# Eight row products on GpSimd, their sums on ScalarE, and a bank order without padding, in a four-layer graph network

**Profiler page.** How to read it: one execution, slowest core, us unless ns; L and a number is a source line. 1 busy time by engine, 2 the same in 40 slices (tenths; PEclk the granted TensorE clock), 3 DMA queues, 4 the chain that set the end, 5 groups by cost and what they waited for, 6 DMA issues and landing times.

```text
span 254.9 us, 4023 instructions; the slowest of 8 cores (252.2 to 254.9 us)
## 1 busy us (share of the span) xinstructions
PE 244.6 (96%) x1562; PEld 222.1 (87%) x1562; DVE 160.9 (63%) x419; ACT 82.1 (32%) x172; POOL 29.9 (12%) x38
## 2 busy tenths in 40 slices
PE   8999999999999999959999999999999999899993
PEld 7689999878999988838999999978889888799992
DVE  2649878889998899796761697985045211233344
ACT  4669313347224311334531050112056123220000
POOL 0000000000000000312442200527400000000220
PEclk9998899999999999997999999999999999999999
DMA  6999999700032000000000000000000000000112
GB/s 141 300 242 369 297 310 342 243 17 3 1 82 68 18 3 0 0 0 0 3 1 3 0 0 3 0 3 0 0 0 3 0 0 3 0 3 0 44 42 82
DMA packets 9555, 16.71 MB, mean 66 GB/s; under 512 B 960, under 2 KB 4416, under 8 KB 9536
## 3 DMA queue, kind: packets, MB, share of 16 engines
q1 hardware_dynamic: 9536, 16.46, 21.2%
HBM read 15.41 MB, written 1.05 MB: 65 GB/s over the span
## 4 chain that ended last, share of the span: by engine, by line
PE 66%; DVE 15%; DMA 7%; SPq 5%; ACT 3%; issue 2%; DVEq 0%; ACTq 0%
PE banks L456 56%; DMA xres<-x_dram 7%; SPq L417 3%; PE banks L601 3%; PE banks L600 3%; PE banks L679 3%; DVE stats L998 2%; DVE slab L966 2%; DVE P_lo L944 1%; DVE Q_lo L946 1%; DVE xres L1030 1%; DVE stage L1100 1%; PE banks L654 1%; DVE W_hi L1210 1%; DVE stage L1259 1%
## 5 line engine op out<-in xcount | busy, mean ns | idle before, releaser
L456 PE MATMUL banks<-A_hi,slab 128*128 128x512 f32 x128 | 39.9, 391 | 0.1
L456 PEld LDWEIGHTS banks<-A_hi,slab 128*128 128x128 f32 x128 | 24.0, 188 | 5.4 <-DVE slab L944 0.3
L456 PE MATMUL banks<-A_lo,slab 128*128 128x512 f32 x64 | 24.9, 389 | 0.0
L771 ACT ACTIVATE std<-mv,eps 128x2 f32<-128x2 f32 (+2 forms) x24 | 7.1, 296 | 53.7 <-DVE mv L1008 53.7
L456 PE MATMUL banks<-slab,A_hi 128*128 128x256 f32 x128 | 23.1, 283 | 0.0
L1421 POOL TENSOR_SCALAR stage<-stage,negm,rstd 128x512 f32<-128x512 f32 x8 | 7.6, 953 | 121.8 <-DVE rstd L1023 121.8
L1421 POOL TENSOR_SCALAR xres<-ytmp,negm,rstd 128x256 f32<-128x256 f32 x14 | 10.7, 774 | 86.1 <-DVE rstd L1023 86.1
L944 DVE TENSOR_TENSOR slab<-ytmp,slab 128x512 fp32r<-128x512 f32 x8 | 5.5, 693 | 23.2 <-ACT slab L926 23.2
L456 PEld LDWEIGHTS banks<-slab,A_hi 128*128 128x128 f32 x128 | 20.0, 192 | 0.0
L513 PE MATMUL banks<-P_hi,A_hi 128*128 128x258 f32 x64 | 18.9, 295 | 0.0
L515 PE MATMUL banks<-P_hi,A_lo 128*128 128x258 f32 x64 | 18.8, 294 | 0.0
(11 more groups left out here) (157 smaller groups left out, 661.5 us busy)
## 6 DMA issues: line engine op xcount, KB each, us to landing
A_raw<-adjT_dram SPq DMA_DIRECT2D x16, 256.0 KB, 10.4
slab_raw<-adj_dram SPq DMA_DIRECT2D x8, 512.0 KB, 17.1
W_raw<-weights_dram SPq DMA_DIRECT2D x10, 256.0 KB, 13.7
xres<-x_dram SPq DMA_DIRECT2D x1, 1024.0 KB, 19.0
xT_raw<-xT_dram SPq DMA_DIRECT2D x3, 256.0 KB, 5.5
out_dram<-xres SPq DMA_DIRECT2D x3, 256.0 KB, 2.6
rows_sb<-rows_dram SPq DMA_DIRECT2D x1, 640.0 KB, 12.9
ytmp<-diag_dram SPq DMA_DIRECT2D x1, 512.0 KB, 13.5
```

Source lines behind the costliest of these rows:

```text
L456: mm = nc.tensor.matmul(o, s, v, start=(start and i == 0), stop=(stop and i == len(passes) - 1), skip_group_check=True)
L771: nc.scalar.activation(std[:, i:i + len(norm[1])], v, ACT.Sqrt, bias=eps[:]).then_inc(std_ready.sem, std_ready.one(norm))
```

**Starting point.**

| | before |
|---|---|
| median of 3 runs | 254.99 us |
| the profiled execution, its own time | 256.77 us |
| its span on the slowest core (core 0) | 254.9 us |
| spans of the 8 cores | 252.2 to 254.9 us |
| granted clock of the 8 cores, mean | 0.982 to 0.990 |
| TensorE busy (PE) | 244.6 us, 96% |
| VectorE busy (DVE) | 160.9 us, 63% |
| ScalarE busy (ACT) | 82.1 us, 32% |
| GpSimd busy (POOL) | 29.9 us, 12% |

**Reference program.**

```python
def hypergraph_conv(x, adj, W, b):
    H = (adj != 0).astype(x.dtype)
    w = adj.reshape(N, -1)[:, :C]                 # the adjacency's first row
    xw = jnp.einsum('ncd,hd->nch', x, W)
    Dn = jnp.einsum('nce,ne->nc', H, w)           # the sums this change is about
    Dn = jnp.where(Dn > 0, 1.0 / Dn, 0.0)
    Be = H.sum(axis=1)
    Be = jnp.where(Be > 0, 1.0 / Be, 0.0)
    m = Be[:, :, None] * jnp.einsum('nce,nch->neh', H, xw)
    return Dn[:, :, None] * jnp.einsum('nce,neh->nch', H, m) + b

# layer 2
h = layer_norm(relu(hypergraph_conv(x, adj, W1, b1)), gamma, beta)
x = layernorm(x + hypergraph_conv(h, adj, W2, b2) + x)
# layer 3: three graph convolutions adj @ (x @ W) + b, relu after the first two
```

**Change tried.**

`node_weight` on VectorE goes. GpSimd multiplies row tile n of H by the weights' row into a buffer (all 8 products stand at the head of its program, ahead of its first norm), and ScalarE adds a product up with an Identity activation that accumulates into `dn[:, n]`, in place. The products use two halves of `stage` for n below 4, and then the first two chunks of W_hi and W_lo by turns. ScalarE's eight sums are put at four places of its program; on VectorE `weights_of_nodes(1)` moves to step 4. And the six `None` entries that filled up the bank order ahead of layer 3's third product are gone, so the jobs A3 and L3 lie in other banks and wait for other jobs.

```diff
@@ -125,7 +125,6 @@
     job(*(("A2", g) for g in PAIRS))
     job(*(("X2", h, f) for h in range(2) for f in range(FC)))
 
-    taken += [None] * (-len(taken) % 8)
     job(*(("A3", g) for g in PAIRS))
     job(*(("L3", g) for g in PAIRS[:-1]), *(("L3 tile", t) for t in LAST))
     return taken, ended
@@ -212,6 +211,8 @@
         with nc.sbuf_tensor("beta_b", [P, HALF], F32) as beta_b:
             pass
         ht = sb("ht", HT_SLOTS * HALF, F32R)
+        with nc.sbuf_tensor("W_hi_raw", [P, WCH * HALF], F32) as W_hi_raw:
+            pass
         W_hi = sb("W_hi", WCH * HALF, F32R)
         with nc.sbuf_tensor("W_raw", [P, WCH * HALF], F32) as W_raw:
             pass
@@ -286,7 +287,7 @@
         w_hi_done, w_split = sem("w_hi_done"), sem("w_split")
         const_in, rows_in, const_made, beta_made = (sem(n) for n in ("const_in", "rows_in", "const_made", "beta_made"))
         x_in, diag_in, diag_added, diag_back, stored = (sem(n) for n in ("x_in", "diag_in", "diag_added", "diag_back", "stored"))
-        wrow_in, dn_made = sem("wrow_in"), sem("dn_made")
+        wrow_in, product_made, dn_made = (sem(n) for n in ("wrow_in", "product_made", "dn_made"))
         xt_first_in, first_hi, first_split = (sem(n) for n in ("xt_first_in", "first_hi", "first_split"))
         dve_step, warm_made = sem("dve_step"), sem("warm_made")
 
@@ -336,6 +337,13 @@
 
         def adj_chunk(t, h, m):
             return t[:, N * m + HALF * h:N * m + HALF * (h + 1)]
+
+        def node_products(n):
+
+            if n < 4:
+                return stage[:, N * (n % 2):N * (n % 2 + 1)]
+            t = (W_raw, W_hi_raw)[n % 2 == 0]
+            return t[:, W_L0 * HALF:W_L0 * HALF + N]
 
         def diagonal(t, h):
 
@@ -870,9 +878,16 @@
                         src = psum((kind, e // 2))[:, F * (e % 2):F * (e % 2 + 1)]
                     hi((kind, e), Q_hi[:, F * e:F * (e + 1)], src, be[:, e:e + 1])
 
+            def node_weight(n):
+                act.wait_ge(product_made, n + 1)
+                nc.scalar.activation(node_products(n), node_products(n), ACT.Identity, accum_out=dn[:, n:n + 1]).then_inc(dn_made, 1)
+
             edges("T")
+            for n in range(3):
+                node_weight(n)
             for f in range(FC):
                 hi_job(("Z", 0, f), fmajor(P_hi, 0, f))
+            node_weight(3)
             for s in range(STEPS):
                 if s == EARLY_H:
                     hi_job(("Z", 1, 0), fmajor(P_hi, 1, 0))
@@ -886,6 +901,11 @@
                     nc.scalar.activation(slot(s % SLOTS), slot(s % SLOTS), ACT.Relu).then_inc(relu_ready.sem, relu_ready.one(("h", s)))
                 if s == 0:
                     root(("h", (0,)))
+                    node_weight(4)
+                    node_weight(5)
+                if s == EARLY_H:
+                    node_weight(6)
+                    node_weight(7)
                 if EARLY_H <= s - 1 < NT:
                     root(("h", (s - 1,)))
                 if 0 <= s - Y_LAG < NT and (s - Y_LAG) % 2:
@@ -1198,19 +1218,6 @@
             for c in range(NT // 2):
                 make_ht(c)
 
-            def node_weight(n):
-
-                if n == 0:
-                    dve.wait_ge(wrow_in, 16)
-                else:
-                    dve.wait_ge(dn_made, n)
-                if n == 4:
-                    dve.wait_ge(bank_done.sem, bank_done.at(("Z", 0, 1)))
-                junk = stage[:, N:2 * N] if n < 4 else W_hi[:, W_L0 * HALF:W_L0 * HALF + N]
-                nc.vector.scalar_tensor_tensor(out=junk, in0=slab[:, N * n:N * (n + 1)].bitcast(F32), scalar=1.0, in1=ytmp[:],
-                                               op0=ALU.mult, op1=ALU.mult, accum_out=dn[:, n:n + 1]).then_inc(dn_made, 1)
-
-            node_weight(0)
 
             def lo_edge(kind, e, src):
                 lo((kind, e), tile_(Q_hi, e), tile_(Q_lo, e), src, be[:, e:e + 1])
@@ -1228,8 +1235,6 @@
                 lo_edge("T", e, psum(("T", e))[:, 0:F])
             for c in HT_ORDER[HT_AHEAD:]:
                 make_ht(c)
-                if c - HT_AHEAD < 3:
-                    node_weight(c - HT_AHEAD + 1)
 
             def edges2():
                 for e in range(NT):
@@ -1248,8 +1253,6 @@
             for f in range(FC):
                 lo_job(("Z", 0, f), fmajor(P_hi, 0, f), fmajor(P_lo, 0, f))
             weights_of_nodes(0)
-            node_weight(4)
-            node_weight(5)
             split_weight(W_BETA[0])
 
             def rows_sum(t):
@@ -1293,16 +1296,15 @@
             moments(("h", (0,)))
             invert(("h", (0,)))
             split_weight(W_BETA[1])
-            node_weight(6)
             rows_sum(1)
             rows_gather(1)
             moments(("h", (1,)))
             invert(("h", (1,)))
             lo_job(("Z", 1, 0), fmajor(P_hi, 1, 0), fmajor(P_lo, 1, 0))
             lo_job(("Z", 1, 1), fmajor(P_hi, 1, 1), fmajor(P_lo, 1, 1))
-            node_weight(7)
-            weights_of_nodes(1)
             for s in range(EARLY_H, STEPS):
+                if s == 4:
+                    weights_of_nodes(1)
                 rows_step(s)
 
             for h in range(2):
@@ -1424,6 +1426,20 @@
             def apply_tiles(norm):
                 apply(norm, [ytmp[:, F * (t % 4):F * (t % 4 + 1)] for t in norm[1]], [xres[:, F * t:F * (t + 1)] for t in norm[1]])
 
+            pool.wait_ge(wrow_in, 16)
+            for n in range(NT):
+                pool.wait_ge(h_made.sem, h_made.at(n))
+                if n == 0:
+                    pool.wait_ge(bank_done.sem, bank_done.at(("beta", 0)))
+                elif n in (2, 3):
+                    pool.wait_ge(dn_made, n - 1)
+                elif n == 4:
+                    pool.wait_ge(bank_done.sem, bank_done.at(("Z", 0, 1)))
+                elif n == 5:
+                    pool.wait_ge(ht_used.sem, ht_used.at(HT_AHEAD - 1))
+                elif n > 5:
+                    pool.wait_ge(dn_made, n - 1)
+                nc.gpsimd.tensor_tensor(node_products(n), slab[:, N * n:N * (n + 1)].bitcast(F32), ytmp[:], ALU.mult).then_inc(product_made, 1)
             for s in range(STEPS):
                 if 1 <= s <= NT:
                     apply(("h", (s - 1,)), [slot((s - 1) % SLOTS)], [slot((s - 1) % SLOTS)])
```

**After the run.** The edit cost 1.2% of the run time.

The changed kernel takes 258.69 us (median of 4 runs, 257.98 to 258.88); the kernel before took 255.0 us beside it. The ratio is 1.012, with a 95% interval of 1.0089 to 1.015: slower by about 3.1 us. (Ratios here compare undisturbed runs alone and are not the quotient of the two medians, so they can differ a little from it.)

What follows compares the result with a forecast made beforehand. The prediction took TensorE (96% busy) to bound the kernel nearly everywhere, waiting on VectorE where the change acts. Its terms summed as 255.0 - 1.2 - 0.2 - 0.9 = 252.7 us, range 251.0 to 255.0.

Steps and rivals of the forecast that it cites:

- The cost of the moved work: Products on GpSimd at about 2.6 us each and ScalarE's sums at about 1.1 us, in place of VectorE's 1.22 us sums.
- Products 0 to 3 end near 97 us, so the first scaled sum starts near 100 us.: VectorE, freed of four sums (4.9 us) from 96 to 115 us, starts the first scaled sum there, not at 101.4.
- The way to slower: GpSimd's products take 4.2 us each beside busy VectorE, TensorE stands some 6 us longer, about 260 us; chance of slower 0.10.
- The transpose and y(0) wait for GpSimd's and ScalarE's order: Tile 0's norm, behind the products, delays the transpose 0.6 to 2.5 us; sums 6 and 7 precede its hi before y(0).
- the 1.2 us forecast: Gain at the start of y(0): near 113.8 us instead of 114.98, 1.2 us won, not 3.25.
- The clock: The dip behind the wait ahead of y(0), worth up to 1.7 us, likely stays; 0.2 us allowed as gain.
- The bank order: In layer 3 the second A3 job no longer waits for the last split of X2: 0.9 us won.

**Why the prediction was wrong.**

The main cause of the slowdown: while GpSimd multiplies row tiles of H (the products that the change put there), VectorE's plain comparisons (128x512, float32, SBUF to SBUF, one input tensor) stand still. Four of them, which make H transposed for the second half of Z (T multiplied by H), took 2.52 to 2.63 us instead of 0.42 us, each until 0.3 us after the end of a product. VectorE works in program order, so it came to the lo part of Z, which h(0) needs, only at 100.71 us, and TensorE stood for 3.98 us ahead of h(0). With those comparisons written in the accumulating form (0.67 to 0.69 us beside the same products), that wait was gone and the time went from 258.69 to 253.42 us (ratios to before 1.012 and 0.9913). This agrees with the Trainium skill, page SBUF — State Buffer, section "Who interferes with whom": a VectorE instruction in a 2-port mode, which `tensor_scalar` can enter but not in its accumulating form, and one of GpSimd lock each other out for the whole instruction.

Point by point:

- *The cost of the moved work.* I put a product on GpSimd at 2.6 us and its sum on ScalarE at 1.1 us. Measured: 2.40 to 2.59 us, 2.95 us for the first product, and 1.04 to 1.06 us for a sum. Right.
- *"Products 0 to 3 end near 97 us, so the first scaled sum starts near 100 us."* This is the step that failed (the scaled sum is VectorE's first use of the finished sums, on h(0)). The products ended earlier, at 95.5 us, and the fourth sum at 97.0 us, but the scaled sum started at 104.45 us. I took VectorE to be free once its own sums were gone, and never asked what its other instructions do beside a busy GpSimd. TensorE's way from Z to h(0) grew from 10.22 to 14.37 us on core 0.
- *The way to slower.* I saw a conflict of the two engines, but with the roles exchanged: GpSimd would be the one to wait, at 4.2 us a product. Its longest product took 2.95 us; VectorE paid instead. The 260 us named for it is near what was measured, by another mechanism: luck. The 4.2 us rested on a GpSimd norm of 2.21 us, and that looks like the same exclusion with the roles exchanged. The other seven norms of this shape took 0.77 to 0.78 us; this one ran from 104.57 us beside VectorE's instructions with two inputs in SBUF, node sum 6 among them (row below). On core 3 VectorE paid in part: the norm took 1.08 us and the node sum 1.62 instead of 1.22 us. This is read from the rows of the kernel before, and no run tried it.
- *The transpose and y(0) wait for GpSimd's and ScalarE's order.* I forecast that the transpose waits for the norm behind eight products, and y(0) for two of ScalarE's sums. Right, but hidden behind the larger wait: TensorE stood for 1.86 us ahead of y(0), where VectorE had waited for the transpose's hi behind sums 6 and 7. With the comparisons in the accumulating form the wait ahead of the transpose came into view, 2.29 us, within the 0.6 to 2.5 us forecast. From Z to y(0) that kernel gained 0.2 us, not the 1.2 us forecast. Two instructions of four elements, which took 0.86 and 2.10 us beside products 4 and 5 instead of 0.15 and 0.16 us, made the first scaled sum late. That this is what ate the forecast gain is read from the rows; no run changed these two alone. With the norm of tile 0 put ahead of product 6 and sums 6 and 7 a step later as well, Z to y(0) was 2.2 us shorter than before. But the moved sums cost 1.31 us one step later, and the time was 252.76 us, ratio 0.9892, which is not clear of the 253.42 us without the move.
- *The clock.* I expected the dip to 1.2 GHz behind the wait ahead of y(0) to stay. It stayed on core 0, the slowest (granted clock 0.50 from 119.8 to 122.4 us), but not on the other seven; before, four of eight had it. A second came behind the 3.98 us wait, on all cores: on core 0 0.60 from 102.0 to 106.3 us. Between h(0) and the transpose it cost core 0 nearly all of 1.70 us (11.92 us against 10.22).
- *The bank order.* I forecast 0.9 us from the new bank order of layer 3. The wait of 0.81 us there, ahead of the second A3 job, went, A3 to L3 fell from 6.79 to 5.75 us, and with the padding removed alone from the kernel before, the ratio was 0.9967 (0.9944 to 0.999), 0.8 us. Right.

VectorE's node sum beside the long norm, and the next norm, in the kernel before:

```profile
105.08 1.22 DVE L1210 SCALAR_TENSOR_TENSOR W_hi<-slab,ytmp 128x1024 fp32r<-128x1024 f32 x1
...
109.34 0.77 POOL L1421 TENSOR_SCALAR stage<-stage,negm,rstd 128x512 f32<-128x512 f32 x1 [2.56 <-DVE rstd L1023]
```

The sum on core 0: +4.15 us to h(0), +1.70 us to the transpose, -1.60 us from there to y(0), where waits of 0.84 and 2.41 us had become one of 1.86 us, and -1.15 us from y(0) to the end, A3 in it. That is +3.1 us, as much as the ratio says. The spans, 254.9 and 257.1 us, differ by 2.2 us only, because Z began 0.90 us earlier in this execution. That is not a gain of the change: with the bank order alone, Z began 1.5 us earlier on the median core, though nothing ahead of it was changed. On the median core the stretches come to less, 4.24 - 0.79 - 1.04 = 2.4 us, as the clock's dip behind y(0) came on fewer cores.

**What to carry to other kernels.**

Before work is moved to GpSimd, list what VectorE runs in that stretch, and sort it by form. Here plain `tensor_scalar` instructions in float32 from SBUF to SBUF, at 128x512 and at 128x4, and a 128x4 instruction with two inputs in SBUF each waited for a GpSimd instruction to end. The accumulating form, reciprocals, the statistics of the norm, a `tensor_scalar` of one element a partition and instructions with one input in PSUM kept their time. A long GpSimd instruction is then not "beside" VectorE but in its queue, and what counts is whether those VectorE instructions lie on the critical path. And an engine's program order is part of the move: eight products ahead of the first norm made the norm wait for all of them.

**What the runs showed of the hardware.**

- Between two back-to-back products VectorE got exactly one comparison through: four comparisons took as long as four products (10.1 us from 90.70 to 100.79 us). The accumulating form (0.67 to 0.69 us, where the plain one takes 0.42 us beside an idle GpSimd) was the faster one beside the products by nearly 4 to 1.
- A small instruction is held as well: a 128x4 instruction with both inputs in SBUF took 2.10 us instead of 0.16 us, and a 128x4 `tensor_scalar` with a single input 0.86 us instead of 0.15 us, both to within 0.02 us of a product's end.
- A single input in SBUF does not by itself mean a hold: beside a product, a reciprocal of 128x4 took 0.18 us, one of 128x1 0.16 us, a `tensor_scalar` of 128x1 0.15 us and the statistics of a 128x512 tile 0.69 us, as elsewhere.
- GpSimd lost little in return: products beside plain comparisons took 2.43 to 2.59 us, without them 2.40 to 2.42 us. The first product, which begins under the last plain comparisons ahead of the sums of T, took 2.95 us; whether that is a wait or a start was not tried.
- VectorE's subtractions with one input in PSUM (128x256, 0.47 us) and ScalarE's sums (1.06 us) kept their time beside the products.
